# One layer of a graph transformer on one core: edge counts one product later, block bounds read earlier and singly, expert halves weighed on ScalarE, fill tables made on Pool

### What is the reference?

```python
xn = _layernorm(x)
x = x + gnn(xn, W, a, src, dst) + mix(xn, wql, wqr, wk, wv)
# gnn: h = xn @ W;  e = exp(-leaky_relu(al[src] + ar[dst]));  elu(segment_sum(e * h[dst]) / rowsum)
# mix: ((xn @ wql) * (xn @ wqr)) @ ((xn @ wk).T @ (xn @ wv))
xf = _layernorm(x)
p = softmax(max(xf @ gate_W + gate_b, EPS)); idx = top_k(p, 2)
w = max(p, W_THRES); w = w / sum of the two chosen
out = x + einsum('bsef,bse->bsf', xf @ expert_W + expert_b, w on the two chosen) / 2
```

### What was edited?

- TICK_FIRST goes from 3 to 4, AHEAD from 6 to 5 rows (the first entry stays 4).
- The bounds are written as soon as the cumulated block counts are there, with a semaphore of their own. TensorE reads its nine before the slot sums; ScalarE and the DMA queue wait for the new semaphore; VectorE reads one bound ahead of each expert's loop.
- The weighing of each half moves from VectorE into ScalarE's loop; VectorE keeps the bias and the low part.
- Pool makes pad_r and pad_c in 16 operations, in place of three wide ones on VectorE; last_c goes.
- The routing weights are made with fewer operations on VectorE.

```diff
-        AHEAD = [4] + [6] * (NE - 2)
+        AHEAD = [4] + [5] * (NE - 2)
-        TICK_FIRST = 3
+        TICK_FIRST = 4
...
 # Pool
-            G.tensor_tensor(pad_t[:, :], pad_ok[:, :], tokv[:, 0:1].to_broadcast([P, NE]), ALU.mult).then_inc(s_padt, 1)
+            step(G.tensor_tensor(pad_t[:, :], pad_ok[:, :], tokv[:, 0:1].to_broadcast([P, NE]), ALU.mult))
+            for e in range(NE):
+                G.tensor_scalar(pad_r[:, e, :], io16[:, :], pad_at[:, e:e + 1], None, ALU.is_equal)
+                last = G.tensor_scalar(pad_c[:, e, :], io16[:, 0:NSLOT], last_b[:, e:e + 1], pad_t[:, e:e + 1], ALU.is_equal, ALU.mult)
+            last.then_inc(s_pad, 1)
...
 # ScalarE
-            act.wait_ge(s_route, 1)
+            act.wait_ge(s_bounds, 1)
             first_block = [act.value_load(bounds[0:1, e:e + 1], min_val=0, max_val=NBLK) for e in range(NE + 1)]
...
                 with act.Fori(first_block[e], first_block[e + 1]) as i:
-                    act.wait_ge(s_mm, i * 3 + 2)
-                    block_hi(i + 1, 0)
-                    act.wait_ge(s_mm, i * 3 + 3)
-                    block_hi(i + 1, 1)
+                    for h in range(NH):
+                        c = slice(h * HALF, (h + 1) * HALF)
+                        act.wait_ge(s_mm, i * 3 + (2 + h))
+                        block_hi(i + 1, h)
+                        act.wait_ge(s_sc[h], i * 16 + 16)
+                        act.wait_ge(s_ye, i * 2 + (3 + h))
+                        act.sem_inc(s_passed, 1)
+                        nc.scalar.activation(y[:, c], yb[:, c], ACT.Copy, scale=w_slot[:, bass.ds(i, 1)]).then_inc(s_sum2, 1)
...
 # VectorE
+            V.tensor_copy(bounds[:, 1:NE + 1], g_cum[:, :]).then_inc(s_bounds, 1)
...
-            V.tensor_copy(bounds[:, 1:NE + 1], g_cum[:, :])
+            dve.wait_ge(s_gexp, 1)
+            V.tensor_reduce(g_t[:, :], g_p[:, :, :], AX.X, ALU.add)
...
-            link(V.reciprocal(g_t[:, :], g_t[:, :]))
-            link(V.tensor_tensor(g_p[:, :, :], g_p[:, :, :], over_experts(g_t[:, :]), ALU.mult))
-            link(V.tensor_scalar(g_p[:, :, :], g_p[:, :, :], W_THRES, None, ALU.max))
+            link(V.scalar_tensor_tensor(both, g_t[:, :].unsqueeze(1).to_broadcast([P, 2, NT]), W_THRES, both, ALU.mult, ALU.max))
...
-            first_block = [dve.value_load(bounds[0:1, e:e + 1], min_val=0, max_val=NBLK) for e in range(NE + 1)]
+            first_block = [0]
             for e in range(NE):
                 if e + 1 < NE:
                     expert_lo(e + 1, range(AHEAD[e]))
+                first_block.append(dve.value_load(bounds[0:1, e + 1:e + 2], min_val=1, max_val=NBLK))
                 dve.wait_ge(s_bias[e % 2], 16 * (e // 2 + 1))
                 with dve.Fori(first_block[e], first_block[e + 1]) as i:
-                    dve.wait_ge(s_sum2, i * 2 + 1)
                     for h in range(NH):
                         c = slice(h * HALF, (h + 1) * HALF)
+                        dve.wait_ge(s_sum2, i * 2 + (1 + h))
                         dve.wait_ge(s_mm, i * 3 + (1 + 2 * h))
                         V.tensor_tensor(yb[:, c], ps[:, h, :], bias[:, e % 2, c], ALU.add).then_inc(s_ye, 1)
-                        if h == 0:
-                            block_lo(i + 1, 0)
-                        dve.wait_ge(s_sc[h], i * 16 + 16)
-                        dve.wait_ge(s_ye, i * 2 + (3 + h))
-                        V.tensor_scalar(y[:, c], yb[:, c], w_slot[:, bass.ds(i, 1)], None, ALU.mult).then_inc(s_sum2, 1)
-                        if h == 1:
-                            block_lo(i + 1, 1)
+                        block_lo(i + 1, h)
...
 # TensorE, ahead of the slot sums (before: behind them, on s_route)
+            pe.wait_ge(s_bounds, 1)
+            first_block = [pe.value_load(bounds[0:1, e:e + 1], min_val=0, max_val=NBLK) for e in range(NE + 1)]
```

More of the change, by code:

```diff
@@ L197, in gps_layer @@
         pad_r = at("pad_r", SMALL - HALF, [P, NE, P], f16)
-        last_c = at("last_c", EX + 3 * D, [P, NE, NSLOT], f16)
         pad_c = at("pad_c", EX + 3 * D + HALF, [P, NE, NSLOT], f16)
@@ L413, in gps_layer @@
         s_hhi, s_hlo = sem("s_hhi"), sem("s_hlo")
+        s_bounds = sem("s_bounds")
         s_hot, s_counted, s_cadd, s_ig, s_cz = sem("s_hot"), sem("s_counted"), sem("s_cadd"), sem("s_ig"), sem("s_cz")
@@ L623, in _ @@
             load_expert(1, range(KB))
-            sp.wait_ge(s_route, 1)
+            sp.wait_ge(s_bounds, 1)
             first_block = [sp.value_load(bounds[0:1, e:e + 1], min_val=0, max_val=NBLK) for e in range(NE + 1)]
@@ L1502, in block_lo @@
                                 lt_hi[:, MB * g:MB * g + MB, :].bitcast(f32), ALU.subtract).then_inc(s_llo, 1)
-            dve.wait_ge(s_gexp, 1)
-            link(V.tensor_reduce(g_t[:, :], g_p[:, :, :], AX.X, ALU.add))
-            link(V.reciprocal(g_t[:, :], g_t[:, :]))
-            link(V.tensor_tensor(g_p[:, :, :], g_p[:, :, :], over_experts(g_t[:, :]), ALU.mult))
-            link(V.tensor_scalar(g_p[:, :, :], g_p[:, :, :], W_THRES, None, ALU.max))
+            both = w12[:, :].rearrange("p (c t) -> p c t", c=2)
             link(V.tensor_tensor(g_prod[:, :, :, :], g_pick[:, :, :, :], g_p[:, :, :].unsqueeze(1).to_broadcast([P, 2, NT, NE]), ALU.mult))
-            link(V.tensor_reduce(w12[:, :].rearrange("p (c t) -> p c t", c=2), g_prod[:, :, :, :], AX.X, ALU.add))
+            link(V.tensor_reduce(both, g_prod[:, :, :, :], AX.X, ALU.add))
+            link(V.scalar_tensor_tensor(both, g_t[:, :].unsqueeze(1).to_broadcast([P, 2, NT]), W_THRES, both, ALU.mult, ALU.max))
             link(V.tensor_tensor(g_t[:, :], w12[:, 0:NT], w12[:, NT:2 * NT], ALU.add))
@@ L1513, in _ @@
             link(V.scalar_tensor_tensor(g_t[:, :], g_t[:, :], 1.0 / TOPK, valid[:, :], ALU.mult, ALU.mult))
-            for c in range(2):
-                last = V.tensor_tensor(w12[:, c * NT:(c + 1) * NT], w12[:, c * NT:(c + 1) * NT], g_t[:, :], ALU.mult)
-            link(last)
+            link(V.tensor_tensor(both, both, g_t[:, :].unsqueeze(1).to_broadcast([P, 2, NT]), ALU.mult))
             link(V.tensor_copy(w_part[:, 0, :], w12[:, :]))
@@ L1526, in _ @@
             last.then_inc(s_wtab, 1)
[L1527 to L1532, removed]
             block_lo(0, 0)
@@ L1818, in block_transposes @@
                 last.then_inc(s_tr, 1)
-            pe.wait_ge(s_route, 1)
-            first_block = [pe.value_load(bounds[0:1, e:e + 1], min_val=0, max_val=NBLK) for e in range(NE + 1)]
             pe.wait_ge(s_gx, 16)
```

### Where does the old version spend its time?

How to read it: one execution, slowest core, us unless ns; L and a number is a source line. 1 busy time by engine, 2 the same in 40 slices (tenths; PEclk the granted TensorE clock), 3 DMA queues, 4 the chain that set the end, 5 groups by cost and what they waited for, 6 DMA issues and landing times.

```text
span 1255.1 us, 16236 instructions
## 1 busy us (share of the span) xinstructions
PE 1185.3 (94%) x5799; PEld 1000.1 (80%) x5799; DVE 760.4 (61%) x1515; ACT 304.9 (24%) x412; POOL 489.1 (39%) x441
## 2 busy tenths in 40 slices
PE   6999999999999999999999999899966899999996
PEld 5788888878788899999977878788855688878884
DVE  8979522453334777767665337989667823553544
ACT  2412112232211111111012323333242400421222
POOL 3960677878785000000000007456412434444443
PEclk9999999999999999999999999999967999999998
DMA  5111442844221323211054422353355965694855
GB/s 206 34 34 34 126 112 68 282 118 104 73 52 30 88 95 99 86 55 55 22 151 141 129 96 75 139 205 137 127 210 195 367 130 93 156 310 89 234 93 125
DMA packets 89623, 156.08 MB, mean 124 GB/s; under 512 B 14628, under 2 KB 45086, under 8 KB 89428
## 3 DMA queue, kind: packets, MB, share of 16 engines
q1 hardware_dynamic: 74148, 129.76, 30.4%
q0 software_dynamic: 15408, 25.44, 11.5%
HBM read 112.95 MB, written 42.04 MB: 123 GB/s over the span
## 4 chain that ended last, share of the span: by engine, by line
PE 53%; POOL 23%; DVE 10%; issue 8%; DMA 4%; ACT 1%; DVEq 1%; SPq 0%; POOLq 0%; ACTq 0%
POOL tab_d L671 17%; PE ps L1579 16%; PE ps L1580 15%; PE ps L1581 15%; POOL in L656 4%; DVE e_lo L1409 2%; DMA e_raw<-in_L_ffn_expert_W 2%; PE ps L1707 2%; PE ps L1750 2%; PE ps L1817 1%; DMA q_in<-in_L_mix_w_query_right 1%; PE ps L1666 1%; DVE place_sum L1120 1%; DVE place L1118 1%; DVE place L1117 1%
## 5 line engine op out<-in xcount | busy, mean ns | idle before, releaser
L671 POOL DMA_INDIRECT tab_d<-val_i,addr_i x160 | 209.6, 1310 | 109.3 <-issue 109.3
L1579 PE MATMUL ps<-e_hi,lt_hi 128*128 128x512 f32 x368 | 147.7, 401 | 14.0 <-DVE yb L1554 8.6
L686 POOL TENSOR_TENSOR att_part<-att 128x640 f32<-128x640 f32 x10 | 17.6, 1760 | 356.5 <-PE ps L1581 348.6
L1581 PE MATMUL ps<-e_hi,lt_lo 128*128 128x512 f32 x368 | 145.0, 394 | 0.0
L1580 PE MATMUL ps<-e_lo,lt_hi 128*128 128x512 f32 x368 | 144.8, 394 | 0.0
L1579 PE MATMUL ps<-xt_hi,q_hi 128*128 128x416 f32 (+1 forms) x384 | 143.0, 372 | 0.0
L1580 PE MATMUL ps<-xt_lo,q_hi 128*128 128x416 f32 (+1 forms) x384 | 136.0, 354 | 0.0
L1581 PE MATMUL ps<-xt_hi,q_lo 128*128 128x416 f32 (+1 forms) x384 | 135.5, 353 | 0.0
L774 POOL DMA_INDIRECT out<-y,row_put x46 | 74.8, 1626 | 98.5 <-DVE y L1559 67.8
L1253 DVE TENSOR_TENSOR cnt<-ps,cnt 128x256 f32 x208 | 87.4, 420 | 38.4 <-PE ps L1707 27.0
L1579 PEld LDWEIGHTS ps<-e_hi,lt_hi 128*128 128x128 f32 x368 | 70.1, 190 | 31.0 <-DVE yb L1554 16.8
(11 more groups left out here) (292 smaller groups left out, 2670.3 us busy)
## 6 DMA issues: line engine op xcount, KB each, us to landing
e_raw<-in_L_ffn_expert_W SPq DMA_DIRECT2D x64, 512.0 KB
acc<-in_x SPq DMA_DIRECT2D x18, 512.0 KB, 9.0
w_raw<-in_L_mix_w_key SPq DMA_DIRECT2D x16, 512.0 KB
h_d<-hs SPq DMA_DIRECT2D x18, 256.0 KB
q_in<-q_d SPq DMA_DIRECT2D x9, 512.0 KB
h_in<-h_d SPq DMA_DIRECT2D x9, 512.0 KB, 5.7
mix_d<-ms SPq DMA_DIRECT2D x18, 256.0 KB
mix_in<-mix_d SPq DMA_DIRECT2D x9, 512.0 KB, 3.2
```

The costliest lines, as they stand in the source:

```text
L671: nc.gpsimd.indirect_dma_start(out=tab_d, out_offset=bass.IndirectOffsetOnAxis(ap=addr_i[0:EP, j:j + 1], axis=0), in_=val_i[0:EP, j:j + 1] ...
L1579: nc.tensor.matmul(o, lh, rh, start=(k == 0), stop=False)
L1581: return nc.tensor.matmul(o, ll, rh, start=False, stop=(k == last_k))
```

### How long did it take before?

| | us |
|---|---|
| median of three runs (lowest, highest) | 1256.27 (1254.42, 1256.33) |
| profiled execution: its own time | 1256.91 |
| its span in the profile | 1255.1 |
| TensorE busy, of the span | 1185.3 (94%) |
| VectorE, ScalarE, Pool busy | 760.4, 304.9, 489.1 |
| 925 to 972 (routing, first block): TensorE busy, mean granted clock | 24.46 of 47, 0.68 of full speed |
| 972 to 1255 (the other blocks): TensorE busy | 261.7 of 283 |
| TensorE waits from 960 on: for yb (4 times), for the low part of a block | 8.6, 4.3 |
| Pool compares of 125x160 f16 in the first stage: median, longest | 0.609, 6.893 |

### What was predicted before the run?

TensorE was taken to bound both places touched, except for short waits. Ticks nothing, start of the experts -4 us, later changes of expert +5, last half -0.3: sum +1 us, 1257.3 us, range 1251.5 to 1262.

### Faster or slower?

Slower: a run takes 0.58% more time than it did.

Over 20 launches of each kernel the median went from 1254.94 to 1263.12 us (lowest 1251.84 and 1256.6). The ratio is 1.0058, with a 95% interval of 1.0045 to 1.0071: about 7.3 us lost (0.0058 of 1256). One launch of the changed kernel took 4567.75 us, and the ratio goes by the other 19. The profiled execution of the changed kernel took 1260.6 us, its span is 1258.8.

What follows compares the result with a forecast made beforehand.

Steps and rivals of the forecast that it cites:

- danger of 3 to 5 us to the first block: Start of the experts, slow side: Pool's 16 small operations, held up by VectorE, could delay the first block by 3 to 5 us.
- The ticks: Ticks one product later: the first pair's 1.90 us wait turns into a longer second one at the query unit; worth nothing.
- The start of the experts: First to third expert: 2.4 us gained by five rows ahead, 1.5 us by loads that start earlier; -4 us.
- The later changes of expert: Four later changes: ScalarE casts rows 5 to 7 behind the weighing, low parts start later; about +1.3 us each, +5 us.

### Why was the prediction wrong?

I had forecast 1257.3 us, a loss of 1 us, in a range of 1251.5 to 1262; the change took 1263.12.

**The main cause: Pool's 16 small operations for the tables pad_r and pad_c.** I left them out of the sum and named them only as a danger of 3 to 5 us to the first block. With the tables alone put back on VectorE, the changed kernel fell from 1.0058 to 1.0007 of the time before, that is 6.4 us (4 to 9 with the intervals of both). TensorE's first expert product came 17.9 us behind the end of the routing in the changed kernel and 7.9 us with the tables on VectorE, and of these 10.0 us 7.2 were left at the last half. Only 2.8 us were taken back on the way. The operations take 8.5 us even when nothing disturbs them, eight pairs of 0.59 and 0.47 us, where VectorE's three wide ones took 2.0; and four of them took longer while VectorE ran tok_w or the low parts of weight rows, which adds 6.3 us. The step that failed is leaving out of the sum a term whose price, 0.6 us for a compare of like size, stood in the profile: sixteen of those in a row do not fit into the 6.6 us that stood in the kernel before between pad_t on Pool (done at 945.16) and the product of the tables (951.78).

The Trainium skill, SBUF — State Buffer, section Who interferes with whom, states that a VectorE instruction with two SBUF inputs contends with a GpSimd (Pool) instruction that reads SBUF, and calls the port pair that they share an exclusive lock. The trace agrees: pad_c took 2.58 and 3.36 us beside runs of e_lo, which read two SBUF tiles, and 0.48 us elsewhere, and a pad_r beside a block's low part, which reads one of its two inputs from PSUM, took its usual 0.59. Each hold was longer than one instruction, to the end of a run of two or three e_lo. No run changed what VectorE does beside the tables, so the cause of the holds rests on these rows.

**The ticks: "worth nothing" failed.** I said that the first wait would turn into a longer second one, because VectorE stands for a query unit that comes by DMA. That held in the main: 1.90 us went, and the next wait grew from 1.85 to 2.66 us, and to 3.1 and 4.1 in two runs with later ticks on the kernel before. But I looked no further than the first six products. One product later, VectorE's register reads of the bucket offsets, which fall into every second product, meet the products that also multiply query halves two times in three instead of one in three. There a read takes about 0.60 to 0.69 us, not 0.37, and the next pair comes 0.2 to 0.3 us late as a rule: 14 late pairs, before 6. The later start alone, on the kernel before, cost 0.50% (interval 0.31 to 0.69); with the reads moved back into the old products it cost 0.17% (0.01 to 0.33), with 5 late pairs. Undone within the change, the later start gave back 0.26%, 3.3 us. The traces show about 2.2 us of such a loss; the rest of the 0.50% is not placed. Why a read is longer in those products was not tried.

**The start of the experts: -4 us, about right in size, but in part by luck.** The reads of the bounds and the shorter arithmetic alone gave 0.9974 of the time before, -3.3 us, and stood 3.5 us ahead at the third expert's second block, where I had said that the arrival of the rows sets the gain. But 2.4 of my 4 us were to come from five rows ahead in place of six, and this run kept six: TensorE still waited 4.05 us at that block for the yb behind the sixth row. So the earlier reads were worth more than the 1.5 us I had left for them. What five rows ahead are worth by themselves was not run.

**The later changes of expert: +5 us, right in mechanism, too large, and one side only.** The chain of eight low parts does start later: VectorE waits 1.13 us for ScalarE's cast at each change. From the last half of the third, fifth and sixth expert to the first half of the next it took 11.5 to 11.6 us in the changed kernel and 10.9 to 11.1 both in the kernel before and with the weighing put back on VectorE. That is about 0.6 us a change, where I had 1.3. From the third expert's second block to the last half the changed kernel lost 2.7 us on the kernel before, from +0.8 to +3.5, and 2.8 us with the tables on VectorE, from -6.5 to -3.7. How much of that is the weighing stays open: with it put back on VectorE the stretch still lost 2.8 us, and with nothing but later ticks, which leave the stretch as it was, 1.9. What I missed is what the weighing gives back earlier: with it on ScalarE and five rows ahead, tables on VectorE, the third expert's second block came another 3.0 us sooner than with the earlier reads alone (58.1 against 61.1 us behind the end of the routing), and in the changed kernel it came 4.5 us sooner than with the weighing put back on VectorE (65.4 against 69.9). The times do not show this gain: with the weighing put back the ratio was 1.0070 (1.0046 to 1.0094), against 1.0058.

**The sum.** By the ratios: bounds -0.26%, tables +0.51%, ticks +0.26% as undone in the change. Together +0.51%, against +0.58% measured; what is left, for the weighing and the five rows ahead together, lies within the intervals.

### What carries over to other kernels?

- Moving work to an idle engine is priced by that engine's own rows, one operation at a time: sixteen small Pool operations cost 8.5 us against 2.0 us for three wide ones, before anybody holds them up, and they stood ahead of the one product that starts the next stage.
- A loop that is shifted by one step against another keeps its mean load, but not what falls together: check what happens every second or third step before calling a shift free.
- The work that a step moves off an engine must be credited where that engine is late, not only charged where the new one is: with the weighing on ScalarE the traces show 3.0 to 4.5 us given back at the start of the experts and about 0.6 us lost at a later change.

### What did the runs show of the hardware?

- Pool operations of 128x128 and 128x29 elements took 0.59 and 0.47 us: over four times the elements cost a quarter more, so most of the price did not grow with the elements. The Trainium skill, Perfetto Trace Analysis, section GPSIMD Engine Instruction, advises to trust the spacing of starts over the reported spans there; here both agree, 956.26 to 957.30 for a pair of 0.59 and 0.48.
- Held Pool operations waited for whole runs of e_lo on VectorE, 2.58 us through two of them and 3.36 us through three; beside tok_w a pad_r of 1.82 us ended 0.37 us ahead of the end of the run.
- A read of eight offsets into VectorE's registers took 0.37 us in some products and about 0.60 to 0.69 in others; nine single reads in a lump had taken 5.19 us.
- After TensorE's 9.7 us of standing, eight expert products ran at 0.61 to 0.63 us a piece before they came down to 0.39; the granted clock was 0.52 of full speed between 960 and 965, close to the lower of the two levels of 1.2 and 2.4 GHz, and 1.00 between 965 and 970. With the tables back on VectorE, without that standing, three ran at 0.63.
